# Causal mask of the score tiles: from a TensorE product into PSUM to a GpSimd addition in SBUF

### Which function is being tuned?

```python
q = jnp.einsum('bpd,hde->bphe', x, W_Q) + b_Q      # k, v alike
scores = jnp.einsum('bqhe,bkhe->bhqk', q, k) / ATTN_SCALE
causal = jnp.tril(jnp.ones((S, S), bool))
scores = jnp.where(causal, scores, IGNORE)         # IGNORE = -100000.0
attn = jax.nn.softmax(scores, axis=-1)
z = jnp.einsum('bkhe,bhqk->bqhe', v, attn)
out = jnp.einsum('bqhe,hed->bqd', z, W_O) + b_O
x = _layernorm(x + out)                            # then the feed-forward stage, and a second layernorm
```

### What was edited?

The fourth product of the diagonal tiles, with its two bf16 operands, is gone. A float32 mask tile of 128x128 stays in SBUF, and GpSimd adds it to the first 128 columns of the copy of each diagonal tile in its slot, as a new item `mask` in the list. For diagonal tiles the maximum on VectorE (now an item of its own, `max`, later in the list than the copy) waits for that addition and reads the slot instead of the bank; a bank with a diagonal tile is free once it is copied. The maximum over all four blocks of a group (`tmax`) moves from 2.2 to 2.75 positions after the group's last tile.

```diff
--- before.py
+++ after.py
@@ -36,6 +36,8 @@
 NT = len(TILES_IN)
 ENDS = [4, 12, 24, 40]
 SBANKS = 3
+MAXED = [i for i in range(NT) if not (TILES_IN[i][1] == 0 and TILES_IN[i][0])]
+DIAGONAL = [i for i in range(NT) if TILES_IN[i][1] >= 4 * TILES_IN[i][0]]
 SLOTS = 27
 PRING = 4
 UNITS = ("q0", "k0", "q1", "k1", "q2", "k2", "q3", "v0", "v1", "k3", "v2", "v3")
@@ -44,8 +46,8 @@
 
 
 AFTER = dict(
-    copy=1.45, exp=1.2, hi=2.05, sum=1.2, lo=2.25, total=0.45, tsum=0.8, rinv=0.9, z=0.5, norm=1.2,
-    early=0.05, diag=1.9, tmax=2.2, top=0.55, after=0, vx=0, v=0.75, w0=1.5, w1=2.45, sep=0.2)
+    copy=1.45, mask=1.7, masked=2.1, exp=1.2, hi=2.05, sum=1.2, lo=2.25, total=0.45, tsum=0.8, rinv=0.9, z=0.5, norm=1.2,
+    early=0.05, diag=1.9, tmax=2.75, top=0.55, after=0, vx=0, v=0.75, w0=1.5, w1=2.45, sep=0.2)
 
 
 def width(i):
@@ -128,6 +130,11 @@
         pos = S_AT + i
         put(pos, "s", i)
         put(pos + AFTER["copy"], "copy", i)
+        if kt >= 4 * g:
+            put(pos + AFTER["mask"], "mask", i)
+            put(pos + AFTER["masked"], "max", i)
+        elif i in MAXED:
+            put(pos + AFTER["copy"], "max", i)
         post = pos + LAG - LEAD
         put(post, "sub", i)
         put(post + AFTER["exp"], "exp", i)
@@ -230,14 +237,14 @@
 
 class Map:
 
-    ZONES = {"x": 64, "w": 18, "even": 24, "k": 16, "v": 16, "odd": 32, "pt": 16, "q": 16, "own": 5}
+    ZONES = {"x": 64, "w": 18, "even": 24, "k": 16, "v": 16, "odd": 32, "pt": 16, "q": 16, "own": 5.5}
 
     def __init__(self, nc):
         self.nc, self.next = nc, {}
         at = -(-nc.sbuf_base // 64) * 64
         for zone, kib in self.ZONES.items():
             self.next[zone] = at
-            at += kib * 1024
+            at += int(kib * 1024)
         self.start = dict(self.next)
         assert at <= nc.sbuf_usable_end
 
@@ -298,8 +305,7 @@
     zeros = sb("own", "zeros", [P, 4])
     ones_raw = sb("own", "ones_raw", [P, P])
     ones_r = sb("own", "ones_r", [P, P], F32R)
-    ident_bf = sb("own", "ident_bf", [P, P], BF16)
-    mask_bf = sb("own", "mask_bf", [P, P], BF16)
+    mask = sb("own", "mask", [P, P])
     top4 = sb("own", "top4", [P, 2, GROUPS])
     total4 = sb("own", "total4", [P, GROUPS])
     rinv = sb("own", "rinv", [P, GROUPS])
@@ -324,6 +330,7 @@
     v_lo_ready = sem("v_lo_ready")
     s_full = sem("s_full")
     copied = sem("copied")
+    masked = sem("masked")
     max_done = sem("max_done")
     tmax_full = sem("tmax_full")
     top_ready = sem("top_ready")
@@ -353,7 +360,6 @@
     LAST = [max(n for n, u in enumerate(UNITS) if u[0] == kind) for kind in "qkv"]
     ring_at, ring_before = ring_units()
     sum_of, SUMS, sum_ends = sum_table()
-    MAXED = [i for i in range(NT) if not (TILES_IN[i][1] == 0 and TILES_IN[i][0])]
     max_rank = {i: sum(1 for j in MAXED if j <= i) for i in range(NT)}
 
     pair_tiles = range(2 * NT)
@@ -377,7 +383,7 @@
 
         (kind, n), d = ring_before[key]
         h = head.back(d)
-        while h.reg is None and h.add >= H:
+        while h.reg is None and (h.add >= H or h.add == -1):
             (kind, n), d = ring_before[(kind, n)]
             h = h.back(d)
         if kind == "vx":
@@ -467,16 +473,14 @@
 
     def gpsimd(pool):
         pool.memset(ident[:], 0.0).then_inc(consts, 1)
-        pool.memset(ident_bf[:], 0.0).then_inc(consts, 1)
-        pool.memset(mask_bf[:], 0.0).then_inc(consts, 1)
+        pool.memset(mask[:], 0.0).then_inc(consts, 1)
         pool.memset(zeros[:], 0.0).then_inc(consts, 1)
         pool.memset(ones_raw[:], 1.0).then_inc(consts, 1)
-        pool.wait_ge(consts, 5)
-        for m in (ident, ident_bf):
-            pool.affine_select(out=m[:], in_=m[:], compare_op=ALU.not_equal, fill=1.0, base=0,
-                               pattern=[[-1, P]], channel_multiplier=1).then_inc(consts, 1)
-
-        pool.affine_select(out=mask_bf[:], in_=mask_bf[:], compare_op=ALU.is_ge, fill=NEG, base=0,
+        pool.wait_ge(consts, 4)
+        pool.affine_select(out=ident[:], in_=ident[:], compare_op=ALU.not_equal, fill=1.0, base=0,
+                           pattern=[[-1, P]], channel_multiplier=1).then_inc(consts, 1)
+
+        pool.affine_select(out=mask[:], in_=mask[:], compare_op=ALU.is_ge, fill=NEG, base=0,
                            pattern=[[1, P]], channel_multiplier=-1).then_inc(consts, 1)
         pool.tensor_scalar(ones_r[:], ones_raw[:], 1.0, 0.0, ALU.mult, ALU.add).then_inc(consts, 1)
 
@@ -517,6 +521,11 @@
                     pool.tensor_tensor(b_cur[:, n:n + 1], b_raw[:, n:n + 1], zeros[:, n:n + 1], ALU.add
                                        ).then_inc(b_set, 1)
                     split(after, n)
+                elif kind == "mask":
+
+                    s = slot(head.parity, n)
+                    head.wait(pool, copied, NT, n + 1)
+                    pool.tensor_tensor(s[:, 0:P], s[:, 0:P], mask[:], ALU.add).then_inc(masked, 1)
                 elif kind == "lo":
                     w, s = width(n), head.parity
                     eng, rank = sum_of[n]
@@ -672,26 +681,29 @@
                     head.wait(dve, v_hi_ready, GROUPS, n + 1)
                     dve.tensor_tensor(v_lo[:, blk], ring_bank(("vx", n))[:], v_hi[:, blk].bitcast(F32), ALU.subtract
                                       ).then_inc(v_lo_ready, 1)
-                elif kind == "copy":
+                elif kind == "max":
                     g, kt = TILES_IN[n]
-                    if n not in MAXED:
-                        continue
                     w, cols = width(n), columns(n)
-                    bank = score[bank_ring[head.parity * NT + n]]
-
-                    head.wait(dve, copied, NT, n + 1)
+
+
+                    if n in DIAGONAL:
+                        head.wait(dve, masked, len(DIAGONAL), DIAGONAL.index(n) + 1)
+                        src = slot(head.parity, n)
+                    else:
+                        head.wait(dve, copied, NT, n + 1)
+                        src = score[bank_ring[head.parity * NT + n]]
                     if kt == (1 if g else 0):
 
                         h, old = (head, g - 2) if g >= 2 else (head.back(-1), g + 2)
                         h.wait(dve, tmax_full, GROUPS, old + 1)
                     if g == 0 and kt == 0:
-                        i = dve.tensor_copy(top[:, 0, :], bank[:])
+                        i = dve.tensor_copy(top[:, 0, :], src)
                     elif kt == 1 and g:
-                        i = dve.tensor_tensor(top[:, g % 2, :], bank[:], slot(head.parity, n - 1), ALU.max)
+                        i = dve.tensor_tensor(top[:, g % 2, :], src[:], slot(head.parity, n - 1), ALU.max)
                     else:
 
                         head.wait(dve, max_done, len(MAXED), max_rank[n] - 1)
-                        i = dve.tensor_tensor(top[:, g % 2, cols], bank[:, 0:w], top[:, g % 2, cols], ALU.max)
+                        i = dve.tensor_tensor(top[:, g % 2, cols], src[:, 0:w], top[:, g % 2, cols], ALU.max)
                     i.then_inc(max_done, 1)
                 elif kind == "top":
 
@@ -760,7 +772,7 @@
         for_heads(dve, run)
 
     def tensor(pe, fill):
-        pe.wait_ge(consts, 9)
+        pe.wait_ge(consts, 7)
 
         def run(frame_head, items):
             for d, it in items:
@@ -808,16 +820,13 @@
                     back = n - user_before(bank_ring, head.parity, n)
                     head.wait(pe, copied, NT, back + 1)
                     h, j = (head, back) if back >= 0 else (head.back(-1), back + NT)
-                    if j in MAXED:
+                    if j in MAXED and j not in DIAGONAL:
 
                         h.wait(pe, max_done, len(MAXED), max_rank[j])
                     nc.tensor.matmul(out[:, 0:w], k_hi[:, keys], q_hi[:, g % 2, qs], start=True, stop=False)
                     nc.tensor.matmul(out[:, 0:w], k_hi[:, keys], q_lo[:, g % 2, qs], start=False, stop=False)
-                    last = nc.tensor.matmul(out[:, 0:w], k_lo[:, keys], q_hi[:, g % 2, qs], start=False,
-                                            stop=(kt < 4 * g))
-                    if kt >= 4 * g:
-                        last = nc.tensor.matmul(out[:, 0:P], ident_bf[:], mask_bf[:], start=False, stop=True)
-                    last.then_inc(s_full, 1)
+                    nc.tensor.matmul(out[:, 0:w], k_lo[:, keys], q_hi[:, g % 2, qs], start=False, stop=True
+                                     ).then_inc(s_full, 1)
                 elif kind == "tmax":
 
                     head.wait(pe, max_done, len(MAXED), max_rank[ENDS[n] - 1])
```

### Where does the old version spend its time?

The page is one execution under the profiler, slowest core; times in us unless marked ns, Lnnn a source line. Parts: engine busy times, 40 slices in busy tenths (PEclk is TensorE's granted clock), DMA queues, the critical chain, the costliest instruction groups (busy, mean ns, idle before and its releaser), DMA issues.

```text
span 1925.4 us, 33285 instructions
## 1 busy us (share of the span) xinstructions
PE 1862.7 (97%) x9090; PEld 1535.3 (80%) x9090; DVE 1573.2 (82%) x2831; ACT 1206.3 (63%) x2381; POOL 983.5 (51%) x907
## 2 busy tenths in 40 slices
PE   7999999999999999999999999999986699999998
PEld 5888888888888888888888888878875588888886
DVE  4889899899999998989899999989898566645554
ACT  4777777777777777777777777777776112222221
POOL 1566565666666666656566666666656222211110
PEclk9999999999999999999999999999999799999999
DMA  4012021111110111101111111011131555401100
GB/s 131 23 39 50 23 50 28 46 39 45 34 50 23 51 34 39 50 23 51 28 45 35 50 34 46 28 50 27 30 99 60 181 199 188 142 28 44 44 22 23
DMA packets 103000, 107.58 MB, mean 56 GB/s; under 512 B 16561, under 2 KB 73905, under 8 KB 100785
## 3 DMA queue, kind: packets, MB, share of 16 engines
q1 hardware_dynamic: 99824, 100.59, 17.5%
q0 software_dynamic: 1280, 4.20, 0.6%
q10 hardware_dynamic: 1728, 0.79, 0.2%
HBM read 80.25 MB, written 25.30 MB: 55 GB/s over the span
## 4 chain that ended last, share of the span: by engine, by line
PE 91%; DVE 4%; issue 2%; DMA 2%; ACT 1%; POOL 0%; SPq 0%; ACTq 0%; DVEq 0%; POOLq 0%
PE bank L783 9%; PE bank L785 9%; PE bank L784 9%; PE bank L849 7%; PE bank L815 6%; PE bank L816 6%; PE bank L814 6%; PE bank L851 6%; PE bank L850 6%; PE bank L1414 3%; PE bank L1415 3%; PE bank L1154 3%; PE bank L1155 3%; PE bank L1156 3%; PE bank L1398 3%; PE bank L1399 3%
## 5 line engine op out<-in xcount | busy, mean ns | idle before, releaser
L527 POOL TENSOR_TENSOR lo_odd<-p_odd,p_hi 128x512 fp32r<-128x512 f32 (+1 forms) x352 | 394.8, 1133 | 298.2 <-DVE bank L724 117.8
L527 POOL TENSOR_TENSOR lo_even<-p_even,p_hi 128x512 fp32r<-128x512 f32 (+3 forms) x288 | 325.6, 1141 | 229.0 <-ACT p_hi L543 91.0
L783 PE MATMUL bank<-x_hi,w_hi 128*128 128x512 f32 x768 | 321.7, 419 | 13.2 <-DVE x_lo L638 9.7
L694 DVE TENSOR_TENSOR top<-bank,top 128x512 f32<-128x512 f32 (+2 forms) x528 | 308.8, 585 | 10.1 <-ACT p_odd L543 5.1
L785 PE MATMUL bank<-x_hi,w_lo 128*128 128x512 f32 x768 | 303.2, 395 | 0.0
L784 PE MATMUL bank<-x_lo,w_hi 128*128 128x512 f32 x768 | 302.7, 394 | 0.0
L849 PE MATMUL bank<-p_hi,v_hi 128*128 128x512 f32 (+3 forms) x640 | 250.0, 391 | 7.5 <-POOL lo_odd L527 3.3
L851 PE MATMUL bank<-p_hi,v_lo 128*128 128x512 f32 (+3 forms) x640 | 233.9, 366 | 0.0
L815 PE MATMUL bank<-q_lo,k_hi 128*128 128x512 f32 (+3 forms) x640 | 233.1, 364 | 0.0
L814 PE MATMUL bank<-q_hi,k_hi 128*128 128x512 f32 (+3 forms) x640 | 232.5, 363 | 0.6 <-DVE top L694 0.6
L816 PE MATMUL bank<-q_hi,k_lo 128*128 128x512 f32 (+3 forms) x640 | 233.0, 364 | 0.0
(11 more groups left out here) (122 smaller groups left out, 3983.7 us busy)
## 6 DMA issues: line engine op xcount, KB each, us to landing
rinv_all<-rinv_scratch SPq DMA_DIRECT2D x64, 256.0 KB, 3.9
z_scratch<-z_raw SPq DMA_DIRECT2D x64, 256.0 KB, 2.3
zt_raw<-z_scratch SPq DMA_DIRECT2D x16, 1024.0 KB, 4.8
x_raw<-in_xT SPq DMA_DIRECT2D x4, 1024.0 KB, 6.8
f_raw<-in_w SPq DMA_DIRECT2D x16, 256.0 KB, 4.4
f_raw<-in_w2T SPq DMA_DIRECT2D x16, 256.0 KB, 2.5
wo_raw<-in_wo SPq DMA_DIRECT2D x8, 512.0 KB, 3.3
x_t<-in_x SPq DMA_DIRECT2D x16, 256.0 KB, 4.9
```

The costliest lines, as they stand in the source:

```text
L527: pool.tensor_tensor(slot(s, n, True)[:, 0:w], slot(s, n)[:, 0:w], p_hi[:, n % PRING, 0:w].bitcast(F32), ALU.subtract).then_inc(lo_done, 1)
L783: nc.tensor.matmul(out[:], w_hi[:, col, c, :], x_hi[:, c, blk], start=(c == 0), stop=False)
```

### How long did it take before?

| | |
|---|---|
| time, median of 3 runs | 1927.23 us (1926.72 to 1927.53) |
| profiled execution: time, span | 1927.07 us, 1925.4 us |
| busy over the span | PE 97%, PEld 80%, DVE 82%, ACT 63%, POOL 51% |
| chain that ended last | PE 91%, DVE 4%, issue 2%, DMA 2%, ACT 1% |
| attention stage | to about 1480 us, some 88 us per head |

### What was expected?

TensorE was taken as the attention stage's bound: 256 mask products at 0.11 us give 28 us, counted as 24 after the first and last heads, with a few us of possible waits; predicted 1903 us, range 1894 to 1921.

### Faster or slower?

Change in run time: +1.5%.

The changed kernel takes 1955.58 us (median of 4 runs, 1954.33 to 1956.76) against 1927.38 us: ratio 1.0149, 95% interval 1.0137 to 1.0161. It is slower by 28 us, where 24 us less was forecast, and 35 us above the top of the forecast range (1921 us).

What follows compares the result with a forecast made beforehand.

Steps and rivals of the forecast that it cites:

- What TensorE gains: TensorE's stream in the attention stage: dropping 256 mask products saves 0.11 us each on average, 28 us in all.
- a deduction for the first and last heads: First and last heads, where TensorE waits anyway: some of the 28 us gains nothing there, so 24 us is counted.
- about 0.08: TensorE after a 128-column score product: about 0.08 us left to gain, since the next wide product takes 0.28 us anyway.
- GpSimd's added work: GpSimd: 16 additions of 128x128 per head, some 0.46 us each, 7.4 us per head, share from 64% to some 73%.
- VectorE keeps its operations: VectorE: same operations; the faster TensorE takes about a quarter of its 55 us of slack in 600.
- Where VectorE is already late, that costs nothing; a few us may surface: VectorE's maximum waiting for GpSimd, perhaps inside a 1.3 us subtraction: free where already late, a few us over the run.
- The rival named in the prediction: GpSimd's backlog holds VectorE 0.6 us or more at most diagonal tiles; VectorE bounds; about 1945 us; chance of slower 0.10.

### Why was the prediction wrong?

**Main cause.** The kernel became 28 us slower (1927.4 to 1955.6 us). The change moves 256 small products off TensorE, which is worth 21.6 us, and at the same time makes VectorE's maxima of the diagonal tiles longer and later, which costs about 50 us. They are longer because, with both operands in SBUF, VectorE and GpSimd hold each other up, and later because they stand further back in VectorE's list and wait for GpSimd's addition. VectorE had little slack (55 us in 600); it now comes late to the group results that TensorE's list needs next: the idle time before the transposes of the maxima, the transposes of the exponentials' sums and the product that spreads the shift (the three stops below) grew from 8.4 to 56.3 us. Undone one after the other, the parts are these (time differences are differences of the measured ratios, times 1927.4 us; the shares hold for this order of undoing):

| kernel | time, us | step, us | the three stops of TensorE, us |
|---|---|---|---|
| before | 1927.4 | | 8.4 |
| mask product off TensorE, additions on GpSimd, maximum still from the bank and waiting for nobody | 1906.3 | -21.6 | 7.5 |
| and the maximum reads the SBUF copy | 1917.2 | +11.9 | 21.3 |
| and it stands 0.65 positions later in VectorE's list | 1927.7 | +9.4 | 32.2 |
| and it waits for GpSimd's addition: the changed kernel | 1955.6 | +28.9 | 56.3 |

The stops grow by 13.8, 10.9 and 24.1 us, close to the steps in time. (In the kernels of 1917.2 and 1927.7 us GpSimd's sum goes to a spare tile, so the mask is left out of the result.)

**What TensorE gains: right in kind, a little too large.** The prediction took the mask product by the distance between starts, not by its recorded 230 ns: 0.11 us each, 28 us in all, 24 us after a deduction for the first and last heads. With the product gone and the maximum left on the bank, the kernel gained 21.6 us, or 0.084 us each: TensorE's busy time fell by 23.9 us (1862.7 to 1838.8), its idle time rose by 2.9. The timeline of the changed kernel shows the single tile as forecast: the product behind a 384-column tile's score products takes 0.24 us until the next start, where it took 0.31 behind the mask product, and the mask product itself 0.04. (By its own rows, the forecast's "about 0.08" behind a 128-column tile is 0.07; that changes nothing.)

**GpSimd's added work: right in its effect.** The prediction gave 0.46 us for each addition and a share of some 73%. GpSimd's share rose to 74% (443.41 of 600 us); the additions took 0.51 us on average with the maximum on the bank, and 0.63 in the changed kernel. With all 256 of them in and the maximum on the bank the kernel took 1906.3 us, so that work by itself shows in none of the three stops.

**"VectorE keeps its operations": the step that failed.** Their number stayed, their durations did not. The prediction put nothing on the maximum's new operand, SBUF instead of a PSUM bank, which gives it two operands in SBUF. Measured: 1317 to 1366 ns for 512 columns, where a bank gives 680; the 240 maxima of diagonal tiles took 179.1 us instead of 112.3. In the kernel before, with only this operand changed, they took 1050 ns for 512 columns and the kernel 1941.98 us, 1.0068 of before; there the longer maxima held the banks, and TensorE's score products waited 8.6 us instead of 0.6. The timeline of the changed kernel shows how: a 128-column maximum, 281 ns from a bank, took 1.52 us beside a GpSimd multiplication and ended right after it:

```profile
704.12 1.52 DVE L706 TENSOR_TENSOR top<-p_even,top 128x128 f32<-128x128 f32 x1
703.94 1.55 POOL L543 TENSOR_TENSOR z_raw<-z_raw,rinv_all 128x512 f32<-128x512 f32 x1
```

The multiplication ends at 705.49, the maximum at 705.64. The Trainium skill, "SBUF — State Buffer", section "SBUF: two separate sides", states such a lock: a VectorE instruction with two SBUF inputs and a GpSimd instruction that reads SBUF exclude each other for the whole instruction. The trace agrees, with the 705.49 and 705.64 us above, and this pair is the rule: of the 237 maxima from the slot that have a timeline row of their own, 117 took over 15% longer than the mean from a bank, and every one of these ended a fixed time behind the end of a GpSimd instruction that had run beside it (0.54 to 0.56 us for 512 columns, 0.40 to 0.43 for 384, 0.27 to 0.29 for 256, 0.14 to 0.16 for 128). No 512-column maximum from a bank with a row of its own took over 0.69 us. It goes the other way too: GpSimd's additions of 128 columns, 442 ns at the shortest, took up to 1442 ns. The trace of the kernel before held a warning as well, VectorE's product for the shift, with both inputs in SBUF; its shortest took 681 ns for the same 512 columns:

```profile
L706 DVE TENSOR_TENSOR diag<-ident,top 128x512 fp32r<-128x512 f32 x64 | 67.3, 1051 | 0.0
```

**"Where VectorE is already late, that costs nothing; a few us may surface": the second wrong step.** So the prediction judged the maximum's wait for GpSimd's addition. That wait cost 28.9 us, though VectorE's recorded waits for the additions are only some 19 us. Where the wait ends, GpSimd has just gone into its next instruction, as in the group of the timeline above, so the wait can be followed by a collision. Over all 240 maxima, waits and durations together are 198.0 us in the changed kernel, against 167.2 us when the maximum starts as soon as the copy is there; the difference, 30.8 us, is close to the 28.9. Waiting less does not cure it: moving the 512-column maximum 0.6 positions later cut its wait from 17.8 to 5.7 us, left wait and duration together at 82.3 us (82.2 before the move), and made the kernel slower still, 1963.06 us. That fits an account in which not the standing as such counts but the moment at which the group's maximum is complete. And a late VectorE is not free: TensorE works through its list in order, and once per head it stood 1.35 to 2.19 us before the transposes of the maxima.

**The rival named in the prediction** (GpSimd's backlog holds VectorE 0.6 us or more at most diagonal tiles, VectorE becomes the bound, about 1945 us) had the direction, but not the mechanism. The recorded waits for GpSimd are 17.7 us over the 48 maxima of 512 columns, 0.37 us each, and about 1 us in all at the others. TensorE did not wait longer for the exponentials either: before the products with v it stood 7.2 us, 7.5 before the change. The rival left out the two larger things, that the maximum itself would double in time and that it stands later in the list; that its time came nearer to the measured one was luck.

**What stays open.** The cost of the wait with the maximum on a PSUM bank was not isolated: the kernel that waits and reads the bank took 1980.0 us, because the late maxima also held the banks, and TensorE stood 54.0 us before its score products. How the 28.9 us divide into waiting and colliding was not separated by a run either; by the rows, the waits grew by 16.0 us and the durations by 14.8.

### What carries over to other kernels?

When an operand of a VectorE instruction moves from PSUM to SBUF, price the instruction anew: look in the trace for one on VectorE with all inputs in SBUF, and compare its shortest time with its mean while GpSimd works. When work goes from the bound engine to a free one, ask what then waits in order behind the free one: here VectorE, with 9% of slack, was put behind GpSimd, and 21.6 us of gain were given back more than twice. A relief of the bound engine that leaves the other engines' reads and order alone took 1906.3 us, 21.6 us less than before: the maximum comes from the bank, before the mask, since softmax allows any common shift, as long as no masked score lies so far above the others that their exponentials vanish.

### What did the runs show of the hardware?

A VectorE maximum with both operands in SBUF that met a GpSimd instruction ended 0.54 to 0.56 us behind it for 512 columns (0.14 to 0.16 for 128), where an undisturbed one from a bank takes 0.68 us (0.28). By these numbers, an estimate, some 0.13 us of the maximum's work at every width is done while it is held up. A VectorE copy of 512 float32 columns out of SBUF takes 450 ns where it took 681 from PSUM, so a single SBUF input is faster when nobody is in the way. It collides as well: in the kernel with the first maximum of a group moved later, the same copies took 1242 to 1523 ns on average, and one that ran from 749.68 to 751.19 us lay beside a GpSimd subtraction from 749.62 to 750.91. The bf16 mask product of 128 columns, recorded at 230 ns, was worth 0.084 us of the kernel's time each.
